# Loads of x from SyncE, attention 2 read in place, neighbour products of a convolution on 32 rows, and two pieces of work moved in TensorE's order

## The chip, the cores and the metric

The kernel runs on one core of a Trainium2 chip. Its engines are TensorE (PE, with its weight loads shown apart as PEld), VectorE (DVE), ScalarE (ACT), GpSimd (POOL) and SyncE (SP, which here only issues DMAs). ACT can issue DMAs too. The metric is the device time of one execution in microseconds (us).

## The reference

The input x holds 32 images of 16 x 16 pixels with 128 channels, in fp32. Three residual layers follow one another. Shapes and constants are cut to what matters here.

```python
x = x + window_attention(group_norm(x, 32 groups))    # 8x8 windows, 16 heads of 8, relative bias + mask
t = tokens(x)                                         # seen as 4 sequences of 1024 tokens
h = layer_norm(layer_norm(t))                         # 8 heads of 16
q_l, k_l = means of 16 neighbours of q and k          # 64 landmarks
attn1, attn2, attn3 = softmax(q @ k_l.T), softmax(q_l @ k_l.T), softmax(q_l @ k.T)
z = attn2.T / (col * row)
for _ in range(6):                                    # Moore-Penrose iteration
    xz = attn2 @ z
    z = 0.25 * z @ (13*I - xz @ (15*I - xz @ (7*I - xz)))
res = conv(v, w_res)                                  # 33 taps along the tokens, one filter for each head
t = t + layer_norm(t) + (attn1 @ z @ (attn3 @ v) + res) @ w_out + b_out
logits = layer_norm(t) @ Wg + bg                      # 8 experts, the best 2 of each token
t = t + sum over both of weight * (silu(a) * g) @ W2  # a, g = halves of h @ W1 + b1
```

The first layer's attention is computed inside windows of 64 pixels, so the 4 windows of an image are independent. In the second layer attention 2 and its pseudo-inverse exist once for each sequence and head, as 64 x 64 matrices.

## The kernel before, in words

The program is written by hand for each engine, in stages with a barrier of all engines between them: window attention, norm statistics, landmarks, value convolution, pseudo-inverse, attention, norm statistics, experts. Each engine runs its own list in order; semaphores tie the lists together. What one stage saves therefore moves all that come after it.

**Window attention** takes 16 steps of two images (k). Each step has four units (u), one for each half image. The stage is a pipeline: in unit n PE does the scores of unit n, the transposes of the outputs of unit n-3 (L245) and of the probabilities of unit n-2 (L226), the values of unit n-2 (L239) and the output projection of n-3 (L250). Between these stand the pieces for later steps: the queries of step k+1 in unit 0 (L189), its keys in unit 0 (L193), the transposes of x of step k+2 in unit 0 (L170), the group means of k+2 in unit 1 (L176) and the group variance of k+2 in unit 2 (L183, function `group_var`), whose result DVE takes at L327.

x of step k+2 goes into the buffer that step k used (`load_x`, L122 to L126). The load waits until PE has transposed the buffer (`xT_ready`) and until POOL has added the output bias to it (`xb_ready`, L511, `residual_bias`). It is issued by ACT, at the start of unit 0 and ahead of `copy_o` (L437, the copy of the transposed outputs that L250 needs) and `copy_p` (L431, the copy of the transposed probabilities that L239 needs):

```python
if a1 and u == 0:
    load_x(act, k + 2, par)
if l3:
    copy_o(act, l3[0], l3[2])
```

SP spreads the keys of the next step into a block-diagonal buffer with 16 DMAs from on-chip memory to on-chip memory (`spread_k`, L128 to L136), after ACT has copied the keys (L423). At the program's start SP issues the constants, and the first instructions that need one of them wait for all nine (`c_loaded`).

**The value convolution** (L973 to L1015) writes the 33 taps as Toeplitz matrices: `toep[:, h, 1, :]` is the block on the diagonal, `toep[:, h, 0, :]` and `toep[:, h, 2, :]` hold what one half image gives to the other. For each of 8 heads and 2 output halves, PE adds two products of 128 rows, 128 columns and 512 values (L995). Only 16 neighbouring tokens reach across, so the neighbour blocks are zero but in one corner. DVE and ACT copy the results out (L1013, L1007).

**The pseudo-inverse** works on 4 groups of 8 slots. At a group's start DVE copies for each slot the right-hand sides y (L1133, two copies) and attention 2 (L1134, into `am`), PE transposes `am` (L1091), and Gram products follow (L1084). Six rounds run over the 8 slots. At its end PE multiplies by `am` again (L1076), and DVE writes the 16 results into y (L1150).

**The experts** sort tokens in 4 chunks of 8, 20, 24 and 12 tiles of 128 tokens. For each chunk ACT normalises rows, PE transposes them (L1532) and takes the logits (L1541), and DVE ranks them (L1692 to L1734, the gap between the best two last). PE counts the chosen tokens (`counts`, L1549 and L1550); DVE turns the counts into slots (L1747 to L1775), and ACT takes the exponential of the gap (`exp`, L1650). POOL scatters the rows to their slots (L1850), SP loads the sorted tiles (L1498), and PE runs 92 expert steps, the first of whose instructions is L1557. The order around the start is written out: PE does all of chunk 1's logits and then `counts(0)` and `counts(1)`.

## Time and profile before

| what | value |
| --- | --- |
| median of 3 runs | 1483.55 us (1480.25 to 1483.78) |
| profiled execution, its own time | 1483.54 us |
| its span, first to last instruction | 1481.8 us |
| mean granted TensorE clock | 0.918 |
| PE busy over the span | 1257.4 us, 85% |
| DVE, ACT, POOL busy | 922.6, 819.3, 748.9 us |
| PE busy in 45 to 402 us (window attention) | 316.82 of 357.00 us |
| PE busy in 617 to 656 us (convolution) | 36.13 of 39.00 us |
| PE busy in 656 to 940 us (pseudo-inverse) | 264.97 of 284.00 us |
| PE busy in 1082 to 1135 us (experts' start) | 22.54 of 53.00 us |

The busy time says which engine is used most, and the lists of waits and the timeline say what it waits for where it stops. A row of the timeline gives the start, the duration, the engine and line, the operation with its output and inputs, and in brackets how long the engine had been idle and what ended that. A group of neighbouring instructions of one kind stands in one row with its count. Each fp32 matrix product but the transposes is recorded as two passes, so the counts of those rows are twice the program's. The profile names the lines of the kernel before.

### The profile page before, as it was taken

The numbers are of one execution on the slowest core, as the hardware profiler recorded it, in microseconds if no ns is written. First come the engines' busy times: TensorE is split into PE (matmuls) and PEld (weight loads), VectorE is DVE, ScalarE is ACT, GpSimd is POOL, SyncE is SP. The second block draws the span as 40 slices with busy tenths as digits, with TensorE's granted clock in tenths as the row PEclk, the third lists the DMA queues.
The fourth block names the chain that finished last, engine by engine and source line by source line (L and its number), as shares of the span: only waits on it lengthen the run. The fifth ranks groups of instructions, "written<-read, shape, count | busy, mean of one in ns | idle before, by whom it ended". The sixth has DMA issues, their size and how long they took to land. (4 is left out here: it accounts for less than half of the span.)

```text
span 1481.8 us, 45417 instructions
## 1 busy us (share of the span) xinstructions
PE 1257.4 (85%) x17502; PEld 1039.1 (70%) x17502; DVE 922.6 (62%) x2366; ACT 819.3 (55%) x1984; POOL 748.9 (51%) x856
## 2 busy tenths in 40 slices
PE   5889898899769999788999999699954889999960
PEld 3566666666558888548898989688853788988950
DVE  2666666677637676226877878699843646555552
ACT  1465655556448888424464545356644766666630
POOL 2343344434387776005564747222217767774575
PEclk9999999999879999799998989799956999999985
DMA  3100000000020000029000000111042334555552
GB/s 44 28 25 23 24 22 26 27 23 20 5 67 27 24 27 24 8 73 257 3 4 3 4 3 4 32 36 37 20 117 79 105 118 131 160 153 142 137 137 62
DMA packets 144593, 83.69 MB, mean 56 GB/s; under 512 B 39248, under 2 KB 139024, under 8 KB 144400
## 3 DMA queue, kind: packets, MB, share of 16 engines
q1 hardware_dynamic: 127760, 59.96, 14.9%
q0 software_dynamic: 8192, 16.79, 3.6%
q10 hardware_dynamic: 8448, 4.20, 1.0%
q8 instruction: 141, 2.31, 0.6%
q14 instruction: 52, 0.43, 0.1%
HBM read 35.82 MB, written 40.89 MB: 52 GB/s over the span
## 5 line engine op out<-in xcount | busy, mean ns | idle before, releaser
L1159 POOL TENSOR_TENSOR pi_base<-pi_wy,pi_lin 128x320 f32<-128x320 f32 x192 | 159.2, 868 | 158.4 <-ACT pi_lin L1124 158.4
L525 POOL TENSOR_TENSOR wa_sc<-wa_sc,wa_mx 128x1024 f32<-128x1024 f32 x64 | 121.7, 1902 | 203.8 <-DVE wa_mx L340 203.8
L1850 POOL DMA_INDIRECT x_sorted<-moe_vn,moe_idx x128 | 131.0, 1024 | 78.3 <-DVE moe_idx L1775 39.9
L1797 DVE SCALAR_TENSOR_TENSOR moe_act<-moe_g,moe_ws,moe_sil 128x256 f32<-128x256 f32 x184 | 80.5, 479 | 125.8 <-ACT moe_sil L1636 123.9
L1858 POOL DMA_INDIRECT moe_gb<-y_sorted,moe_idx x128 | 121.8, 951 | 67.0 <-issue 33.5
L1123 ACT ACTIVATE pi_w<-pi_ps 128x256 f32<-128x256 f32 x192 | 87.2, 454 | 87.9 <-PE pi_ps L1064 87.9
L1139 DVE SCALAR_TENSOR_TENSOR pi_cub<-pi_ps,pi_wy 128x320 f32<-128x320 f32 x192 | 94.4, 492 | 64.0 <-ACT pi_lin L1124 45.1
L1064 PE MATMUL pi_ps<-pi_wy 64*64 64x80 f32 x3072 | 112.5, 230 | 5.2 <-issue 5.2
L334 DVE TENSOR_TENSOR wa_sc<-wa_s,wa_bm 128x512 f32<-128x512 f32 x128 | 82.3, 685 | 53.8 <-PE wa_s L217 53.8
L1070 PE MATMUL pi_ps<-pi_cub,pi_w 64*64 64x80 f32 x3072 | 113.3, 231 | 2.6 <-issue 2.6
L1064 PEld LDWEIGHTS pi_ps<-pi_wy 64*64 64x64 f32 x3072 | 109.7, 134 | 5.7 <-issue 5.6
L1070 PEld LDWEIGHTS pi_ps<-pi_cub,pi_w 64*64 64x64 f32 x3072 | 110.5, 135 | 2.9 <-issue 2.9
L1579 PEld LDWEIGHTS moe_y<-moe_ws,moe_act 128*128 128x128 f32 x736 | 96.6, 193 | 22.0 <-DVE moe_act L1797 17.8
L1579 PE MATMUL moe_y<-moe_ws,moe_act 128*128 128x128 f32 x736 | 98.6, 277 | 14.7 <-DVE moe_yo L1804 14.7
L1124 ACT ACTIVATE pi_lin<-pi_ps 128x320 f32<-128x320 f32 x192 | 99.3, 517 | 0.0
L1565 PE MATMUL moe_a<-moe_xT,moe_ws 128*128 128x256 f32 x368 | 96.9, 386 | 1.4 <-ACT moe_ws L1646 1.4
L239 PEld LDWEIGHTS wa_o<-wa_vx,wa_pT 128*64 128x64 f32 x2048 | 67.7, 138 | 42.2 <-ACT wa_onT L437 30.1
L1569 PE MATMUL moe_g<-moe_xT,moe_ws 128*128 128x256 f32 x368 | 95.1, 381 | 0.0
L239 PE MATMUL wa_o<-wa_vx,wa_pT 128*64 128x18 f32 x2048 | 70.1, 211 | 26.7 <-ACT wa_pT L431 26.6
L1646 ACT ACTIVATE moe_ws<-moe_w_all 128x772 f32 x92 | 78.0, 847 | 23.4 <-issue 23.4
L1144 DVE SCALAR_TENSOR_TENSOR pi_wy<-pi_base,pi_ps 128x320 f32<-128x320 f32 x192 | 81.2, 482 | 5.5 <-PE pi_ps L1070 4.4
L437 ACT ACTIVATE wa_onT<-wa_o 128x128 f32<-128x128 f32 x64 | 17.8, 278 | 115.6 <-PE wa_o L245 83.7
(230 smaller groups left out, 3103.4 us busy)
## 6 DMA issues: line engine op xcount, KB each, us to landing
moe_xr<-x_sorted SPq DMA_DIRECT2D x92, 128.0 KB, 2.6
y_sorted<-moe_yo SPq DMA_DIRECT2D x92, 128.0 KB
wa_x_in<-in_x ACTq DMA_DIRECT2D x16, 256.0 KB, 2.7
wa_kx<-wa_kT SPq DMA_DIRECT2D x256, 16.0 KB
q_scratch<-lm_qs SPq DMA_DIRECT2D x32, 128.0 KB, 1.7
at_qT<-q_scratch SPq DMA_DIRECT2D x32, 128.0 KB, 2.1
out<-keep_t SPq DMA_DIRECT2D x32, 128.0 KB
x_sorted<-pi_zeros SPq DMA_DIRECT2D x2, 1984.0 KB
```

The lines of the kernel that those rows point to most:

```text
L239: m = pe.matmul(o_ps[64 * w:64 * w + 64, c:c + 2 * (HD + 1)], pT[u % 2][:, j, 64 * w:64 * w + 64], vx[k % 2][:, 2 * u + w, j, :, :], start ...
L525: pool.tensor_tensor(sc[u][:, :, :], sc[u][:, :, :], mx[u][:, :].unsqueeze(2).to_broadcast([P, HEADS, E]), ALU.subtract).then_inc(s["sub_d ...
L1064: m = pe.matmul(prod(i, WID)[r, j, :], wy[i][r, j, 0:LM], wy[i][r, j, :], start=True, stop=True)
L1070: m = pe.matmul(prod(i, WID)[r, j, :], w2[i][r, j, :], cub[i][r, j, :], start=True, stop=True)
L1124: act.activation(flat(lin[i]), bank[i][:, 0:LP * WID], ACT.Copy, scale=15.0 / 13.0).then_inc(s[f"lin_done{i}"], 1)
L1139: dve.scalar_tensor_tensor(out=flat(cub[i]), in0=bank[i][:, 0:LP * WID], scalar=-1.0 / 7.0, in1=flat(wy[i]), op0=ALU.mult, op1=ALU.add).th ...
L1159: pool.tensor_tensor(base[i][:, :, :], wy[i][:, :, :], lin[i][:, :, :], ALU.subtract).then_inc(s[f"base_done{i}"], 1)
L1565: m = pe.matmul(a_ps[i % 2][:, f, :], ws[i % WS][:, P * f:P * f + P], xT[i % 2][:, :], start=True, stop=True)
L1569: m = pe.matmul(g_ps[i % 2][:, f, :], ws[i % WS][:, DFF + P * f:DFF + P * f + P], xT[i % 2][:, :], start=True, stop=True)
L1579: m = pe.matmul(y_ps[:, P * b:P * b + P], act_in[i % 2][:, f, P * b:P * b + P], ws[i % WS][:, 2 * DFF + P * f:2 * DFF + P * f + P], start= ...
L1850: pool.indirect_dma_start(out=x_sorted[c][:, :], out_offset=bass.IndirectOffsetOnAxis(ap=idx[:, k, FIRST[c] + T:FIRST[c] + T + 1], axis=0) ...
L1858: pool.indirect_dma_start(out=gb[n % GB][:, :], out_offset=None, in_=y_sorted[c][:, :], in_offset=bass.IndirectOffsetOnAxis(ap=idx[:, k, F ...
```

## The change

There are five edits. SP instead of ACT issues the loads of x, at the start of a step and before the spread of the keys; SP's loop is written out for that. The first two loads stand behind the third of SP's constants. `group_var` moves in unit 2 from behind the scores to behind the transposes. In the convolution each product with the diagonal block is written as two of 64 columns, and each product with a neighbour block as one of 32 rows and 64 columns. The pseudo-inverse reads attention 2 where it lies, without `am`; DVE takes y of the next group slot by slot behind the slot's result. In the experts `counts(0)` goes behind the first logits of chunk 1, and `exp(0)` behind its third normalisation.

ACT's list in the window attention, from the normalisation L445 that ends a step to the exponential L462 in unit 0 of the next, before:

```order
L445 ACTIVATE wa_xn<-wa_xT,wa_gshift,wa_grs 128x8x2x8 x4
L125 DMA wa_x_in<-in_x 128x4x128
L437 ACTIVATE wa_onT<-wa_o 128x2x8x8
L431 ACTIVATE wa_pT<-wa_pt 128x512 x2
L417 ACTIVATE wa_qT<-wa_pr,wa_b_qs 128x512
L462 ACTIVATE wa_sc<-wa_sc 128x1024
```

The same place with the change, where line numbers are 5 higher:

```order
L450 ACTIVATE wa_xn<-wa_xT,wa_gshift,wa_grs 128x8x2x8 x4
L442 ACTIVATE wa_onT<-wa_o 128x2x8x8
L436 ACTIVATE wa_pT<-wa_pt 128x512 x2
L422 ACTIVATE wa_qT<-wa_pr,wa_b_qs 128x512
L467 ACTIVATE wa_sc<-wa_sc 128x1024
```

The load (`wa_x_in`) is gone from ahead of the copy of the outputs (`wa_onT`). PE's list in unit 2 of a step, from the scores (`wa_s`) to the projection of the values (`wa_pr`), before:

```order
L176 MATMUL wa_y<-wa_st,wa_gavg 128x2 x2
L217 MATMUL wa_s<-wa_kx,wa_qT 64x512 x4
L183 MATMUL wa_y<-wa_gsq,wa_gavg 128x2 x2
L245 MATMUL wa_o<-keep_ident,wa_on 128x128
L226 MATMUL wa_pt<-keep_ident,wa_sc 128x128 x8
L202 MATMUL wa_pr<-wa_w_qkv,wa_xn 64x128 x8
```

With the change:

```order
L181 MATMUL wa_y<-wa_st,wa_gavg 128x2 x2
L222 MATMUL wa_s<-wa_kx,wa_qT 64x512 x4
L250 MATMUL wa_o<-keep_ident,wa_on 128x128
L231 MATMUL wa_pt<-keep_ident,wa_sc 128x128 x8
L188 MATMUL wa_y<-wa_gsq,wa_gavg 128x2 x2
L207 MATMUL wa_pr<-wa_w_qkv,wa_xn 64x128 x8
```

The variance (`wa_gsq` times `wa_gavg`) has moved behind both groups of transposes. PE's list at the experts' start, where the last groups of chunk 1 (transposes `moe_tr`, logits `moe_y<-moe_wg`) end, before:

```order
L1541 MATMUL moe_y<-moe_wg,moe_vT 128x8 x4
L1532 MATMUL moe_tr<-keep_ident,moe_vn 128x128 x4
L1541 MATMUL moe_y<-moe_wg,moe_vT 128x8 x8
L1549 MATMUL moe_rt<-moe_chosen,moe_before 128x64
L1550 MATMUL moe_rt<-moe_chosen,moe_ones 128x64
L1549 MATMUL moe_y<-moe_chosen,moe_before 128x160
```

With the change, from the first logits of chunk 1:

```order
L1551 MATMUL moe_y<-moe_wg,moe_vT 128x8 x4
L1559 MATMUL moe_rt<-moe_chosen,moe_before 128x64
L1560 MATMUL moe_rt<-moe_chosen,moe_ones 128x64
L1542 MATMUL moe_tr<-keep_ident,moe_vn 128x128 x4
L1551 MATMUL moe_y<-moe_wg,moe_vT 128x8 x4
```

The counts of chunk 0 (`moe_rt<-moe_chosen`) now come after the first group of chunk 1 instead of the fifth. The diff:

```diff
-        def load_x(act, k, par):
-            at_least(act, s["xT_ready"], k - 1)
-            at_least(act, s["xb_ready"], k - 1)
-            act.dma_start(x_in[par][:, :, :], a["x"][bass.ds(4 * k * P, 4 * P), :].rearrange("(a p) c -> p a c", p=P)
+        def load_x(sp, k, par):
+            at_least(sp, s["xT_ready"], k - 1)
+            at_least(sp, s["xb_ready"], k - 1)
+            sp.dma_start(x_in[par][:, :, :], a["x"][bass.ds(4 * k * P, 4 * P), :].rearrange("(a p) c -> p a c", p=P)
                          ).then_inc(s[f"x_loaded{par}"], 16)
...
             sp.dma_start(ident[:, :], a["ident"]).then_inc(s["c_loaded"], 16)
+            load_x(sp, 0, 0)
+            load_x(sp, 1, 1)
             qkv_b = a["L0_conv_qkv_b"]
...
             def step(sp, k, par, a2, a1):
+                if a1:
+                    load_x(sp, k + 2, par)
                 if a2:
                     spread_k(sp, k + 1, par ^ 1)
-            schedule(sp, step)
+            for k in range(STEPS):
+                step(sp, k, k % 2, k + 1 < STEPS, k + 2 < STEPS)

...
                     scores(pe, k, k % 2, u)
-                if k + 2 < STEPS and u == 2:
-                    group_var(pe, k + 2, n - 3)
                 if n >= 3:
...
                     transpose_p(pe, n - 2)
+                if k + 2 < STEPS and u == 2:
+                    group_var(pe, k + 2, n - 3)
                 if k + 1 < STEPS and u == 0:
...
         def _(act):
-            load_x(act, 0, 0)
-            load_x(act, 1, 1)
             apply_norm(act, 0)
...
                     l1, l2, l3 = lagged(k, par, u, 1), lagged(k, par, u, 2), lagged(k, par, u, 3)
-                    if a1 and u == 0:
-                        load_x(act, k + 2, par)
                     if l3:
...
                 for c_out in range(2):
-                    for c_in in range(2):
-                        m = pe.matmul(conv_ps[h % 2][c_out][:, :, :], toep[:, h, 1 - c_in + c_out, :], v[:, :, c_in, h, :],
-                                      start=(c_in == 0), stop=(c_in == 1))
+                    for half in range(2):
+                        out = slice(64 * half, 64 * half + 64)
+                        pe.matmul(conv_ps[h % 2][c_out][out, :, :], toep[:, h, 1, out], v[:, :, c_out, h, :], start=True, stop=(half == c_out))
+                for c_out in range(2):
+                    rows, out = (slice(96, 128), slice(0, 64)) if c_out else (slice(0, 32), slice(64, 128))
+                    m = pe.matmul(conv_ps[h % 2][c_out][out, :, :], toep[rows, h, 2 * c_out, out], v[rows, :, 1 - c_out, h, :], start=False, stop=True)
                 m.then_inc(s["conv_ready"], 1)
...
         ident, a_all, y_all, crinv = keep["ident"], keep["attn2"], keep["y"], keep["crinv"]
-        am = sb("am", [P, LP, LM])
         at = sb("at", [P, 2, P])
...

+        def own(g, i):
+            n = SLOTS * g + i
+            return a_all[:, n * LP * LM:(n + 1) * LP * LM].rearrange("p (j m) -> p j m", j=LP)
+
         def gram_of(i):
...

-            def apply(i):
+            def apply(g, i):
                 for j in range(LP):
                     for r in HALF:
-                        m = pe.matmul(prod(i, LD)[r, j, :], am[i][r, j, :], wy[i][r, j, LM:WID], start=True, stop=True)
+                        m = pe.matmul(prod(i, LD)[r, j, :], own(g, i)[r, j, :], wy[i][r, j, LM:WID], start=True, stop=True)
                 return m
...
                 for i in range(SLOTS):
-                    pe.wait_ge(s[f"am_ready{i}"], g + 1)
+                    at_least(pe, s[f"z_out{i}"], 2 * g)
                     for b in range(2):
-                        m = pe.transpose(bank[i][:, P * b:P * b + P], am[i][:, 2 * b:2 * b + 2, :].rearrange("p j m -> p (j m)"), ident[:, :])
+                        m = pe.transpose(bank[i][:, P * b:P * b + P], own(g, i)[:, 2 * b:2 * b + 2, :].rearrange("p j m -> p (j m)"), ident[:, :])
                     m.then_inc(s[f"at_ready{i}"], 1)
...
                             pe.wait_ge(s[f"wy_ready{i ^ 1}"], 7 * g + 1)
+                            pe.wait_ge(s[f"y_in{i}"], 2 * (g + 1))
                         square(i).then_inc(s[f"sq_ready{i}"], 1)
...
                     pe.wait_ge(s[f"wy_ready{i}"], 7 * g + 7)
-                    apply(i).then_inc(s[f"z_ready{i}"], 1)
+                    apply(g, i).then_inc(s[f"z_ready{i}"], 1)

...
             dve.memset(zeros[:, :], 0.0).then_inc(s["zeroed"], 1)
+            def take_y(n, i):
+                for hh in range(2):
+                    dve.tensor_copy(wy[i][HALF[hh], :, LM:WID], own_block(y_all, n, hh)[HALF[hh]]).then_inc(s[f"y_in{i}"], 1)
+
+            for i in range(SLOTS):
+                take_y(i, i)
             for g in range(IMGS // SLOTS):
-                for i in range(SLOTS):
-                    n = SLOTS * g + i
-                    for hh in range(2):
-                        dve.tensor_copy(wy[i][HALF[hh], :, LM:WID], own_block(y_all, n, hh)[HALF[hh]]).then_inc(s["y_in"], 1)
-                    dve.tensor_scalar(am[i][:, :, :].rearrange("p j m -> p (j m)"), a_all[:, n * LP * LM:(n + 1) * LP * LM],
-                                      1.0, None, ALU.mult).then_inc(s[f"am_ready{i}"], 1)
                 with dve.Fori(0, ROUNDS) as r:
...
                         dve.tensor_scalar(own_block(y_all, n, hh)[HALF[hh]], prod(i, LD)[HALF[hh]], crinv[HALF[hh], 0:1], None,
-                                          ALU.mult).then_inc(s["z_done"], 1)
+                                          ALU.mult).then_inc(s[f"z_out{i}"], 1)
+                    if g + 1 < IMGS // SLOTS:
+                        take_y(n + SLOTS, i)

...
                 logits(1, g)
+                if g == 0:
+                    counts(0)
                 if g + 2 < groups(1):
                     transpose_rows(1, g + 2)
-            counts(0)
             counts(1)
...
                     copy_rows(1, g - 1)
+                if g == 2:
+                    exp(0)
             copy_rows(1, groups(1) - 1)
-            exp(0)
             exp(1)
```

## Rows read from the trace of the kernel before

**Rows 1.** Waits, 45 to 530 us: engine, line, releaser: total us, times, longest

```profile
ACT wa_onT L437 <- POOL wa_xb L511: 29.2, 12, 2.6
...
PE wa_y L183 <- DVE keep_t L353: 9.0, 13, 0.8
```

**Rows 2.** Timeline of a window-attention step: start, us, engine, line [idle <-releaser]

```profile
292.86 1.02 PE L189 MATMUL wa_pr<-wa_xn,wa_w_qkv 128*128 128x512 f32 x2
...
293.90 0.39 ACTq L125 DMA_DIRECT2D wa_x_in<-in_x  x1
294.50 0.28 ACT L437 ACTIVATE wa_onT<-wa_o 128x128 f32<-128x128 f32 x1 [2.47 <-POOL wa_xb L511]
...
295.42 1.11 PE L239 MATMUL wa_o<-wa_vx,wa_pT 128*64 128x18 f32 x32 [1.53 <-ACT wa_pT L431]
...
297.64 0.60 PE L170 MATMUL wa_xT<-keep_ident,wa_x_in 128*128 128x128 f32 x4
...
298.18 1.09 PE L217 MATMUL wa_s<-wa_kx,wa_qT 64*64 64x512 f32 x8
```

**Rows 3.** DMA issues on the page: count, KB each, us to landing

```profile
wa_x_in<-in_x ACTq DMA_DIRECT2D x16, 256.0 KB, 2.7
```

**Rows 4.** Timeline of the same step, from its unit 2 to the next step

```profile
301.64 8.69 SPq L135 DMA_DIRECT2D wa_kx<-wa_kT  x12
...
304.24 0.29 DVE L347 TENSOR_TENSOR wa_on<-wa_o,wa_rec 128x128 f32<-128x128 f32 x1
...
304.88 0.58 PE L183 MATMUL wa_y<-wa_gsq,wa_gavg 128*128 128x2 f32 x4 [0.69 <-DVE keep_t L353]
...
305.31 0.31 PE L245 MATMUL wa_o<-keep_ident,wa_on 128*128 128x128 f32 x1
...
312.78 1.09 PE L217 MATMUL wa_s<-wa_kx,wa_qT 64*64 64x512 f32 x8
```

**Rows 5.** Timeline of the start: the loads of x and the constants' last landing

```profile
0.72 1.04 ACTq L125 DMA_DIRECT2D wa_x_in<-in_x  x2
...
8.03 0.23 DVE L370 COPY wa_b_vx<-wa_b_v 128x128 f32<-128x128 f32 x1 [3.85 <-DMA keep_nhalf<-in_nhalf]
```

**Rows 6.** Line 995, the convolution: ns min/median/max, first and last start

```profile
L995 PE MATMUL vc_ps<-keep_v,vc_toep x64: 590/606/697, 625.5 to 653.4; 128*128 128x512 f32 x64
```

**Rows 7.** Timeline of the same step: half-width products of unit 2

```profile
306.43 1.09 PE L202 MATMUL wa_pr<-wa_w_qkv,wa_xn 128*64 128x128 f32 x16
```

**Rows 8.** Timeline of the pseudo-inverse between groups 0 and 1

```profile
729.81 5.01 DVE L1150 TENSOR_SCALAR keep_y<-pi_ps,keep_crinv 64x64 f32<-64x64 f32 x16
...
735.50 0.40 DVE L1133 COPY pi_wy<-keep_y 64x64 f32<-64x64 f32 x2
...
735.64 5.18 PE L1091 MATMUL pi_ps<-keep_ident,pi_am 128*128 128x128 f32 x16 [2.60 <-DVE pi_am L1134]
...
740.75 2.52 PE L1084 MATMUL pi_ps<-pi_at 64*64 64x64 f32 x84
```

**Rows 9.** Timeline of the pseudo-inverse's start: first transposes, first Gram products

```profile
656.70 0.44 PE L1091 MATMUL pi_ps<-keep_ident,pi_am 128*128 128x128 f32 x2 [2.68 <-DVE pi_am L1134]
...
661.81 2.41 PE L1084 MATMUL pi_ps<-pi_at 64*64 64x64 f32 x80
```

**Rows 10.** Timeline of the experts' start

```profile
1094.40 0.17 DVE L1734 TENSOR_TENSOR moe_gap<-moe_top 128x8 f32<-128x8 f32 x1
...
1101.73 0.67 PE L1549 MATMUL moe_rt<-moe_chosen,moe_before 128*128 128x64 f32 x2
...
1102.94 0.29 DVE L1747 TENSOR_TENSOR_SCAN moe_incl<-moe_seg,moe_rt 128x64 f32<-128x64 f32 x1 [8.38 <-PE moe_rt L1550]
...
1106.20 1.31 POOL L1850 DMA_INDIRECT x_sorted<-moe_vn,moe_idx  x1 [32.73 <-DVE moe_idx L1775]
...
1131.43 1.25 PE L1557 MATMUL moe_tr<-keep_ident,moe_xr 128*128 128x128 f32 x4 [15.21 <-DMA moe_xr<-x_sorted]
```

**Rows 11.** Waits of the engines from 1120 to 1482 us

```profile
PE moe_tr L1557 <- DMA moe_xr<-x_sorted: 15.2, 1, 15.2
```

## The prediction

> **What bounds the kernel now.** I read four views, in this order. First the busy time of the engines by stage: PE is the busiest engine in every long stage but one, the experts' start, so elsewhere only work or idle time of PE itself counts. Second the list of waits. The reader is to look there for waits that PE's own order doesn't explain: ACT stands 12 times before L437 until POOL's bias sum (29.2 us in all), and PE 13 times before L183 until DVE's residual (9.0 us) [rows 1]. Third the timeline at each edited place, to see which wait ends last there. Fourth the DMA list, for how long a load takes to land. A barrier of all engines ends each stage, so a stage's gain reaches the end whole. Durations are those of the profiled execution, whose own time of 1483.54 us is the median of the runs (1483.55 us); the sum is made against it. A change under 0.3%, some 4.5 us, can't be told from none.
>
> **The loads of x.** Before, the load at the head of ACT's list holds back `copy_o` and `copy_p`: `copy_o` starts at 294.50 after 2.47 us idle, the DMA being issued at 293.90. PE has finished the queries at 292.86 + 1.02 = 293.88, but the values start at 295.42, after 1.53 us idle [rows 2]. With the load on SP, `copy_o` could start 2.47 us earlier, the copies would be done ahead of the queries' end, and the values would follow right behind: up to 1.5 us gained in a step. What is late next? Between values and transposes of x lie 297.64 - 295.42 = 2.2 us [rows 2]; unhindered, the transposes would start at 293.9 + 2.2 = 296.1. They need x of step k+2, which still can't be issued before POOL's sum, about 293.9, and lands 2.7 us after issue [rows 3], at 296.6. So the landing becomes the bound: transposes at about 296.65, not 297.64, and the scores of unit 1 (298.18) move with them. That is 1.0 us. 13 steps have a load behind which a copy waits (14 loads inside the loop, the first without a copy behind it; the waits name 12 [rows 1]). I take 13 x 1.0 = **-13.0 us**. Bounds: the idle time of 1.53 us goes whole, -19.9; half of my value, if SP is late or x lands later, -6.5.
>
> On SP the load stands ahead of the 16 key DMAs. These are issued at 8.69 / 12 = 0.72 us each; the last ends at 310.33, and the scores that need them come at 312.78 [rows 4]. That leaves 2.45 us less their landing. As ACT copies the keys earlier too, SP starts earlier by about what the step loses, so I count nothing; if this cover is gone, the step can't shrink (a rival below).
>
> At the program's start the two loads now stand among SP's constants. On ACT they took 1.04 us to issue, and the first copy on DVE waits for the last constant until 8.03 [rows 5]; that wait heads the chain to the first scores. I take **+1.0 us**, between 0 and 1.3.
>
> **The group variance.** Before, L183 starts at 304.88, 0.69 us late, because DVE adds the residual, and the transposes follow at 305.31. They need only DVE's division L347, which ends at 304.24 + 0.29 = 304.53, that is 0.35 us ahead of L183 [rows 4]. Of these I count 0.2, as the signal from DVE to PE takes some. L183 costs the same 0.43 us (305.31 - 304.88) further back, and PE waits for DVE's answer to it only behind the values. 13 x 0.2 = **-2.6 us**. Bounds: nothing, or the whole wait of 9.0 us [rows 1].
>
> **The convolution.** 64 passes run from 625.5 to 653.4, one each (653.4 - 625.5) / 63 = 0.443 us, so a head of 8 passes costs 3.54 us [rows 6]. With the change a head has 8 passes of 64 columns on 128 rows and 4 of 64 columns on 32 rows. What do two halves cost side by side? In the window attention 16 passes of 64 columns take 1.09 us, 0.068 each [rows 7], while 4 transposes of the full width and as many values take 0.60, 0.15 each [rows 2]: two halves cost what a full one costs. So the diagonal products cost 4 full passes as before. The two neighbour products use other rows and other columns, so they should run side by side too, as the four 64 x 64 tiles of the scores do, 8 passes of 512 values in 1.09 us [rows 2]. That is 6 times 0.443 instead of 8: -0.89 a head, -7.1 in all. Against it stands the change of shape. A pass lasts 0.606 us, 0.16 more than the distance of two starts [rows 6]; if a pass of another shape must wait until the one before is out, a head pays twice 0.16, 2.6 us in all, and -4.5 remain. I take **-5.0 us**. Bounds: -7.1, and +14 if nothing runs side by side (12 passes instead of 8, 8 x 4 x 0.443).
> The Trainium skill, page "TensorEngine Tiling (Array Packing)", section "Key Properties", states that changing the tiling mode, not just the tile, drains TensorE; by that rule the term is the -4.5 us and not the -7.1 us, and no row here shows the two shapes of this product in turn.
>
> **The pseudo-inverse.** Between two groups DVE writes z from 729.81 for 5.01 us (0.63 a slot), then copies y and attention 2; the transposes run at DVE's pace from 735.64, 5.18 us, and the Gram products start at 740.75 [rows 8]. So a slot costs (740.75 - 735.64) / 8 = 0.64 us there. With the change a slot costs DVE 0.63 + 0.40 for the y copies [rows 8], and its transposes may start once z is written. The last z is out at 729.81 + 7 x 1.03 + 0.63 = 737.65, and the transposes of this slot and the copy behind them take about 0.7 (0.44 for transposes [rows 9], the rest for ACT): Gram at 738.35, 2.4 us earlier. Three times: **-7.2 us** (bounds 0 and -8). In the first group the slots came from DVE at 0.64 us too, from 656.70 to the Gram products at 661.81, while a slot's transposes take PE 0.44 [rows 9]; without the wait 8 x 0.2 = **-1.6 us** (bounds 0 and -3, as part of the 2.68 us that PE idles ahead of them could go too). Reading `keep_attn` instead of a copy costs PE nothing: same shape, same type. The added wait for y in round 0 has been met by then, as the copies are done before the Gram products end.
>
> **The experts' start.** DVE has chunk 0's gap at 1094.57, yet PE takes the counts at 1101.73, behind all of chunk 1's logits; DVE's scan starts at 1102.94 after 8.38 us idle, POOL scatters from 1106.20, and PE starts on the first tile at 1131.43 after 15.21 us idle [rows 10]. Now the counts come once the choice is there, about 1093.4, and need 1.2 us (1101.73 to 1102.94); the scan follows DVE's gap at 1094.65. All that hangs on it moves by 1102.94 - 1094.65 = **-8.3 us**. PE's wait of about half a microsecond and the counts now stand ahead of chunk 1's logits, and ACT's exponential with its table load stands ahead of two normalisations; both have PE's 15.2 us of idle time as cover. The wait is the only one of its kind [rows 11], so chunk 1's tiles aren't waited for. Bounds: -8.4, or -5 if chunk 1's later slots hold up POOL.
>
> **Sum.** +1.0 - 13.0 - 2.6 - 5.0 - 7.2 - 1.6 - 8.3 = -36.7 us, hence 1483.5 - 36.7 = 1446.8, that is **1447 us**.
>
> **The rivals.**
> 1. *The load's landing gives the gain back.* If x lands so late that the steps gain half or nothing, and the convolution's shapes cost all they save, 13 - 6.5 + 5 = 11.5 to 18 us are missing: 1458 to 1465. For it: the landing is the new bound by my own working, and SP's queue carries the keys as well. Against: SP is idle when the load is due, and the key DMAs of the step before were issued long ago.
> 2. *All goes through.* No landing bound (-19.9), convolution -7.1, variance -2.6, the rest as above: 1483.5 - 45 = 1438. For it: 2.7 us is a median and the range between 1.0 and 1.53 is narrow. Against: x would have to land within 2.2 us.
> 3. *Tiles wait for each other.* The convolution takes 12 passes a head, +14 instead of -5: 1466. For it: two accumulations share a bank. Against: the tiles of the scores and the halves of the values do run side by side [rows 2, 7].
> 4. *Slower than before: the keys.* Loads and key DMAs share SP's queue. If sharing stretches the issue of a key DMA, the next step's scores wait. The slack is 2.45 us at most [rows 4]; beyond it each 0.1 us an issue costs 1.6 us a step. The other edits save 36.7 - 13.0 = 23.7 us, so the kernel is slower once each of 13 steps grows by 1.8 us: with the slack that is (1.8 + 2.45) / 16 = 0.27 us an issue, 0.99 instead of 0.72. At 1.05 us a step grows by 16 x 0.33 - 2.45 = 2.8 us, and the time is 1483.5 + 13 x (2.8 - 1.8) = 1496. For it: SP has to do both, and in order. Against: x should land at 296.6, and the last 12 of the 16 key DMAs begin at 301.64.
>
> **How the numbers follow.** Forecast (1440 to 1455) 0.60, rival 1 0.16, rival 2 0.12, rival 3 0.05, rival 4 0.05, little effect of everything 0.02. The range that holds 8 in 10 takes in rival 2 and most of rival 1: 1435 to 1463. Faster 0.92, within 0.3% 0.03, slower 0.05.
>
> **What would show it.** Right: L437's wait for POOL gone from the list of waits, each step about 1.2 us shorter; PE waiting for the landing of x ahead of its transposes; head to head 2.7 to 3.1 us in the convolution; Gram products some 8.5 us behind the first z; scatters from about 1098 us of the old count less what was saved before. Wrong: a wait of the scores for the keys, passes of 64 columns one behind the other, or the first tile's wait unchanged.

## The result: 1433.87 us, 13 us below the forecast

The changed kernel takes 1433.87 us (median of 4 runs, 1429.95 to 1434.1), the kernel before 1483.66 us beside it. The ratio is 0.966, with a 95% interval from 0.9635 to 0.9685. That is 49.8 us less, where 36.7 were forecast, and just outside the range, whose low end was 1435 us. The page of the profile after (busy time, share of the span, instructions):

```profile
span 1432.3 us, 45406 instructions
...
PE 1236.2 (86%) x17534; PEld 1025.6 (72%) x17534; DVE 915.4 (64%) x2334; ACT 818.9 (57%) x1984; POOL 748.1 (52%) x856
```

PE is busy 21 us less than before. Where the span went, cut at the starts of the same instructions in both traces (first scores of a step, first product of the convolution, first transposes of the pseudo-inverse, DVE's first instruction in the experts, first tile):

| stretch | before | after | difference | forecast |
| --- | --- | --- | --- | --- |
| start to the first scores | 36.0 | 36.3 | +0.3 | +1.0 |
| step 0 | 21.9 | 25.3 | +3.4 | 0 |
| steps 1 to 13 | 298.8 | 267.1 | -31.7 | -15.6 |
| steps 14 and 15, norms, landmarks, Toeplitz blocks | 268.8 | 267.3 | -1.5 | 0 |
| convolution, to the pseudo-inverse's first transposes | 31.2 | 25.4 | -5.8 | -5.0 |
| pseudo-inverse and attention | 424.8 | 417.6 | -7.1 | -8.8 |
| experts, to the first tile | 49.9 | 41.8 | -8.1 | -8.3 |
| the rest | 350.3 | 351.4 | +1.1 | 0 |

Rounding aside these are the 49.5 us between the spans. One row holds more than the whole miss: steps 1 to 13 gained 16.1 us beyond the forecast, twice what it gave them.

**Inside a step** the chain is the one forecast. The waits from 45 to 530 us:

```profile
ACT wa_onT L442 <- PE wa_o L250: 81.5, 64, 2.4
...
PEld wa_xT L175 <- DMA wa_x_in<-in_x: 14.5, 13, 1.2
...
PE wa_xT L175 <- DMA wa_x_in<-in_x: 3.7, 13, 0.4
```

The wait for POOL of [rows 1] is gone, and in 13 steps PE now waits for x, as the prediction said. The timeline of one step, whose first scores start at 246.41:

```profile
246.41 1.09 PE L222 MATMUL wa_s<-wa_kx,wa_qT 64*64 64x512 f32 x8
...
249.34 0.37 SPq L125 DMA_DIRECT2D wa_x_in<-in_x  x1
249.43 1.01 PEld L244 LDWEIGHTS wa_o<-wa_vx,wa_pT 128*64 128x64 f32 x32 [0.76 <-issue]
...
252.04 0.66 PE L175 MATMUL wa_xT<-keep_ident,wa_x_in 128*128 128x128 f32 x4 [0.22 <-DMA wa_x_in<-in_x]
252.62 1.09 PE L222 MATMUL wa_s<-wa_kx,wa_qT 64*64 64x512 f32 x8
```

The values (L244) no longer start after the 1.53 us of idle time of [rows 2]. The load is issued at 249.34, and the transposes start 2.70 us later. Unit 0 takes 252.62 - 246.41 = 6.21 us. In the kernel before the step of [rows 2] began here:

```profile
290.81 1.09 PE L217 MATMUL wa_s<-wa_kx,wa_qT 64*64 64x512 f32 x8
```

So its unit 0 took 298.18 - 290.81 = 7.37 us, and the step, up to 312.78 [rows 4], 21.97 us. Unit 2 of the changed kernel, the place of the variance:

```profile
258.69 0.29 DVE L352 TENSOR_TENSOR wa_on<-wa_o,wa_rec 128x128 f32<-128x128 f32 x1
...
259.04 0.33 PE L250 MATMUL wa_o<-keep_ident,wa_on 128*128 128x128 f32 x1 [0.40 <-DVE wa_on L352]
...
260.07 0.51 PE L188 MATMUL wa_y<-wa_gsq,wa_gavg 128*128 128x2 f32 x4
```

The transposes start 0.06 us after the end of DVE's division (258.98); before, they started 305.31 - 304.53 = 0.78 us after it, behind L183 [rows 4].

**The clock** makes the difference between a step and 13 of them. Stretches of the kernel before (length; busy time and instructions of PE, PEld, DVE, ACT, POOL; mean granted clock, where 1.00 is 2.4 GHz and 0.50 the other level, 1.2 GHz; DMA share; GB/s): steps 1 to 13 together, then two steps one after the other.

```profile
58.00:356.70 298.70, 265.53 (x3277) 185.42 (x3276) 198.93 (x454) 172.95 (x339) 125.83 (x92) 0.95 0.09 24
...
245.10:267.10 22.00, 19.45 (x254) 13.70 (x252) 15.36 (x35) 13.29 (x27) 9.71 (x8) 1.00 0.10 25
267.10:290.80 23.70, 21.08 (x253) 14.13 (x252) 15.37 (x35) 13.28 (x27) 9.71 (x8) 0.93 0.09 24
```

The same 13 steps of the changed kernel:

```profile
61.60:328.70 267.10, 253.71 (x3278) 177.36 (x3276) 198.74 (x454) 175.06 (x339) 125.96 (x92) 1.00 0.10 27
```

Before, a step with 1.00 took 22.0 us and PE was idle for 2.55 us of it. In 7 of the 13 steps part of it ran at the lower level; six of these took 1.4 to 1.9 us longer and one 3.2. The step behind [rows 2] and [rows 4] was one of the six undisturbed ones. After, every one of the 13 steps takes 20.4 to 20.7 us at 1.00, on average 20.55. So 13 x (21.97 - 20.55) = 18.5 us of the 31.7 are the shorter chain, and 13.2 us are falls of the clock that no longer come.

**The other stages.** The convolution, two heads:

```profile
596.02 1.94 PE L997 MATMUL vc_ps<-keep_v,vc_toep 128*64 128x512 f32 x8 [0.58 <-ACT vc_toep L1007]
...
597.89 1.07 PE L1000 MATMUL vc_ps<-keep_v,vc_toep 32*64 32x512 f32 x4
...
598.89 2.00 PE L997 MATMUL vc_ps<-keep_v,vc_toep 128*64 128x512 f32 x8
```

Eight passes of 64 columns start 1.87 us apart from the four on 32 rows, which is 4 x 0.43 and 0.15 more; the four take 1.00, which is 2 x 0.43 and 0.14 more. So both kinds run side by side, and each change of shape costs about 0.14 us. From the first start to the last end it is 23.6 us, before 28.5 [rows 6]. The rest of that row of the table, 0.9 us, lies behind the convolution: PE idles 1.82 us ahead of the first transposes of the pseudo-inverse, where it idled 2.68 us until DVE's copy [rows 9].

The pseudo-inverse, from the first z of group 0 to the next Gram products:

```profile
692.12 0.60 DVE L1158 TENSOR_SCALAR keep_y<-pi_ps,keep_crinv 64x64 f32<-64x64 f32 x2
692.75 0.41 DVE L1139 COPY pi_wy<-keep_y 64x64 f32<-64x64 f32 x2
...
700.89 1.35 PE L1091 MATMUL pi_ps<-pi_at 64*64 64x64 f32 x40
```

That is 8.77 us, where [rows 8] show 10.94; a slot costs DVE 1.07 us (693.19 to the next). The start, against [rows 9]:

```profile
621.46 1.94 PE L1098 MATMUL pi_ps<-keep_ident,keep_attn 128*128 128x128 f32 x16 [1.82 <-PEq L41]
...
623.33 1.73 PE L1091 MATMUL pi_ps<-pi_at 64*64 64x64 f32 x98
```

The eight slots take 623.33 - 621.46 = 1.87 us, 0.23 each, instead of 5.11. The experts' start, against [rows 10]:

```profile
1051.09 0.66 PE L1559 MATMUL moe_rt<-moe_chosen,moe_before 128*128 128x64 f32 x2 [0.65 <-DVE moe_chosen L1737]
...
1052.28 0.29 DVE L1759 TENSOR_TENSOR_SCAN moe_incl<-moe_seg,moe_rt 128x64 f32<-128x64 f32 x1
...
1055.56 1.31 POOL L1862 DMA_INDIRECT x_sorted<-moe_vn,moe_idx  x1 [24.50 <-DVE moe_idx L1787]
...
1080.92 1.27 PE L1567 MATMUL moe_tr<-keep_ident,moe_xr 128*128 128x128 f32 x4 [10.10 <-DMA moe_xr<-x_sorted]
```

The scan follows the counts by 1.19 us as before, and PE's wait for the first tile falls from 15.21 to 10.10 us: counted from the stage's start the tile comes 8.1 us earlier, and PE's own part of the routing ends 8.1 - 5.1 = 3.0 us earlier.

### The profile page after: what moved, and what is told of

The parts are those of the page before. It is cut to its first block and busy times, and to the rows that moved or that the text cites. A ratio compares the mean times of both kernels' runs of the same rounds, so it can differ in the third digit from the quotient of the medians.

```text
span 1432.3 us, 45406 instructions
## 1 busy us (share of the span) xinstructions
PE 1236.2 (86%) x17534; PEld 1025.6 (72%) x17534; DVE 915.4 (64%) x2334; ACT 818.9 (57%) x1984; POOL 748.1 (52%) x856
## 5 line engine op out<-in xcount | busy, mean ns | idle before, releaser
L1589 PEld LDWEIGHTS moe_y<-moe_ws,moe_act 128*128 128x128 f32 x736 | 97.5, 195 | 21.3 <-DVE moe_act L1809 17.2
L244 PEld LDWEIGHTS wa_o<-wa_vx,wa_pT 128*64 128x64 f32 x2048 | 67.1, 138 | 22.2 <-issue 22.2
L345 DVE TENSOR_REDUCE wa_mx<-wa_sc 128x16 f32<-128x1024 f32 x64 | 78.1, 1220 | 2.2
L436 ACT ACTIVATE wa_pT<-wa_pt 128x512 f32<-128x512 f32 x128 | 69.6, 595 | 15.7 <-PE wa_pt L231 15.7
```

What stands on the lines that cost most here:

```text
L1589: m = pe.matmul(y_ps[:, P * b:P * b + P], act_in[i % 2][:, f, P * b:P * b + P], ws[i % WS][:, 2 * DFF + P * f:2 * DFF + P * f + P], start= ...
```

## The experiments

The question was why steps 1 to 13 gained 31.7 us. Theory A: PE's idle time in a step stands ahead of the falls of the clock, and the change took enough of it away. Theory B: the falls have another cause, such as the load that ACT issues, or come by chance. Clock and length of steps 1 to 13 are told from each run's profiled execution, the time from all its runs.

**x_only.** The loads on SP alone.

```diff
-            load_x(act, 0, 0)
...
-                    if a1 and u == 0:
-                        load_x(act, k + 2, par)
...
+                if a1:
+                    load_x(sp, k + 2, par)
```

> The kernel before with one edit: SP issues the loads of x (loop written out). Theory A: PE's idle time in unit 0 of each step stands ahead of the falls of the granted clock; before, steps 1 to 13 took 298.7 us with a mean granted clock of 0.95, and 13 x 21.97 = 285.6 us had all been like the step that I read. With the idle time gone, the falls go too: a step of 21.97 - 1.1 = 20.9 us, steps 1 to 13 near 272 us at 1.00, the time near 1457 us. Theory B: the falls come from something else (the wait for the variance, or the place in the program) and stay: steps 1 to 13 near 298.7 - 14.3 = 284 us at 0.95, the time near 1470 us.

Measured: 1464.03 us, ratio 0.985 (0.9822 to 0.9878). Steps 1 to 13:

```profile
61.70:338.20 276.50, 259.49 (x3277) 180.98 (x3276) 198.78 (x454) 175.83 (x339) 125.91 (x92) 0.98 0.10 26
```

Ten steps take 20.8 to 21.0 us, as forecast for the chain (-1.1 us), three take 22.5. Most of the falls go, not all: nearer to A's 272 than to B's 284 us. This edit alone gives 22.3 us of the 31.7.

**var_only.** The group variance moved alone, nothing else.

> The kernel before with one edit: the group variance behind the transposes in unit 2. Theory A (the idle time of unit 0 brings the falls): the falls stay, 0.2 to 0.37 us a step go, steps 1 to 13 near 295 us at 0.95, the time near 1479 us. Theory B (the wait ahead of the variance brings them): the falls go, steps 1 to 13 near 281 us at 1.00, the time near 1466 us.

Measured: 1479.86 us, ratio 0.9959 (0.9935 to 0.9982). Steps 1 to 13:

```profile
61.50:354.00 292.50, 263.14 (x3277) 183.14 (x3276) 199.01 (x454) 172.20 (x339) 125.83 (x92) 0.96 0.09 25
```

Six steps take 21.4 to 21.9 us, about 0.4 less, and seven of 13 are still longer by some 1.7 us. So the wait ahead of the variance alone isn't what brings the falls.

**fill.** The kernel before with more work for PE in its wait.

```diff
+            if k != 0:
+                pe.matmul(pr_ps[:, :], w_qkv[:, 0:P], xn[:, :, :], start=True, stop=True)
             pe.matmul(pr_ps[:, :], w_qkv[:, 0:P], xn[:, :, :], start=True, stop=True).then_inc(s["q_ready"], 1)
```

> The kernel before, in which PE computes the queries' projection twice from step 1 on (two more passes of 512 values, the same result), so that 1.02 of the 1.53 us in which it waits for ACT in unit 0 are filled. No wait is taken away. Theory A (idle time brings the falls): fewer falls, steps 1 to 13 between 286 and 292 us at 0.98 to 1.00, the time 1470 to 1477 us, faster than before with more work. Theory B: the falls stay, 299 us or more, the time 1484 us or more.

Measured: 1480.41 us, ratio 0.9968 (0.9946 to 0.9991). Steps 1 to 13:

```profile
63.60:352.30 288.70, 267.04 (x3307) 185.89 (x3306) 198.92 (x455) 173.04 (x339) 125.03 (x92) 0.99 0.09 25
```

With two passes more in each step the 13 steps are 10 us shorter. An undisturbed step still takes 22.0 us, so nothing became faster by itself; only two steps are longer instead of seven. In this execution step 0 took 27.6 us at a low clock, which gave 5.7 us back. The median of all ten runs lies 4.1 us under the kernel before beside it (1484.48) and above A's 1470 to 1477, so A was right here in the direction and not in the size. The mean granted clock of the ten runs is 0.918 to 0.925 (median 0.921), of 17 runs of the kernel before 0.912 to 0.921 (median 0.916), so the direction isn't that of one execution. This is a plain sign for A: the same loads, issued by ACT, ACT's same wait, only PE less idle.

**wait_kept.** The changed kernel, in which ACT waits for POOL's sum again, without the load.

```diff
+                    if a1 and u == 0:
+                        at_least(act, s["xb_ready"], k + 1)
                     if l3:
                         copy_o(act, l3[0], l3[2])
```

> The changed kernel, but ACT waits for POOL's bias sum at the start of unit 0, as it did ahead of its load; the load itself stays on SP. Theory A (the wait, not the issue on ACT, costs the time, and idle time brings the falls): PE idles about 0.9 us again ahead of the values, a step takes 20.55 + 0.45 = 21.0 us at full clock, and some falls come back: steps 1 to 13 between 273 and 283 us at a clock under 1.00, the time 1440 to 1450 us. Theory B (it was the issue on ACT's queue): 267 to 269 us at 1.00, the time near 1434 us.

Measured: 1436.49 us, ratio 0.967 (0.9645 to 0.9695). Steps 1 to 13:

```profile
58.50:331.10 272.60, 251.87 (x3281) 178.79 (x3280) 198.94 (x455) 172.27 (x339) 125.94 (x92) 1.00 0.10 27
```

The step is 20.96 us, as expected of A for its length. But no falls came back in this execution, where A expected some: a wait of this size, with the variance moved, was not enough. And of the 1.1 us that the loads on SP save, the wait itself explains only about 0.4; the rest is the time that ACT spent on issuing behind it (in [rows 2] 0.6 us lie between the issue at 293.90 and the copy at 294.50). Here ACT's copy follows the end of POOL's sum by 0.19 us, in the kernel before by 0.85.

**both_waits.** As before, and the variance in its old place.

> The changed kernel with both waits back: ACT waits for POOL's bias sum ahead of its copies, and the group variance stands in its old place; the loads stay on SP. Theory A (it is PE's idle time in a step, of whatever cause, that brings the falls of the clock): a step of 20.96 + 0.37 = 21.3 us at full clock, and falls in some steps, as in the kernel with the loads on SP alone, which has about the same idle time (20.9 us and 3 falls): steps 1 to 13 between 279 and 285 us. Theory B (a load issued by ACT brings the falls): none, steps 1 to 13 near 277 us at 1.00.

Measured: 1447.54 us, ratio 0.976 (0.9716 to 0.9803). Steps 1 to 13:

```profile
64.00:340.70 276.70, 252.68 (x3277) 178.03 (x3276) 198.72 (x455) 172.19 (x339) 125.39 (x92) 1.00 0.10 26
```

In the profiled execution B's number came: 21.3 us a step and no falls. Its runs scatter in two groups, though, two near 1444 us with a mean clock over the whole span of 0.931 and 0.932, two near 1451 us with 0.926 and 0.924. Where the lower clock of the latter two fell no trace shows, so this alone decides nothing.

**x_early.** The changed kernel with idle time added and nothing else: PE transposes x ahead of the values, so that it waits for the landing there.

```diff
+                if k + 2 < STEPS and u == 0:
+                    transpose_x(pe, k + 2, k % 2)
                 if 0 <= n - 2 < N:
                     values(pe, n - 2)
...
-                if k + 2 < STEPS and u == 0:
-                    transpose_x(pe, k + 2, k % 2)
```

> The changed kernel, in which PE transposes x of step k+2 ahead of the values instead of behind the keys' projection, so that it stands idle until x has landed: about 2.5 us more in unit 0 of 13 steps, at loads that SP issues. At full clock a step takes 20.55 + 2.5 = 23.1 us, steps 1 to 13 300 us, the time near 1467 us. Theory A (idle time brings the falls): falls in more than half of the steps, 1.6 us each, steps 1 to 13 between 310 and 325 us, the time 1477 to 1492 us. Theory B: no falls, 300 us, 1467 us.

Measured: 1483.95 us, ratio 1.0 (0.9976 to 1.0024), all that the change had gained and more in this stage. The wait, and then steps 1 to 13 and one of the steps:

```profile
64.07 0.66 PE L175 MATMUL wa_xT<-keep_ident,wa_x_in 128*128 128x128 f32 x4 [2.65 <-DMA wa_x_in<-in_x]
```

```profile
58.30:378.40 320.10, 277.14 (x3281) 187.43 (x3280) 198.48 (x455) 175.25 (x339) 126.08 (x92) 0.92 0.09 23
...
81.40:107.50 26.10, 22.67 (x256) 15.19 (x260) 15.10 (x35) 13.44 (x28) 9.66 (x8) 0.87 0.08 21
```

An undisturbed step takes 22.7 to 23.0 us; ten of the 13 take 24.3 to 26.1. With SP issuing the loads and PE idle by 2.65 us the falls are back in more steps than before. All ten runs agree: their mean granted clock is 0.912 to 0.918, where the four of the changed kernel have 0.929 to 0.933. Together with the fill this settles the direction for A: idle time put in brings falls, work put in takes some away, and falls come with either issuer of the loads.

How much idle time a step can hold before a fall comes isn't settled. In the profiled executions, the idle time of PE in an undisturbed step and the number of the 13 steps with a fall were: changed kernel 1.0 us, none; xb_first_before (below) 1.0, one; x_only 1.3, three; wait_kept 1.6, none; fill 1.7, two; both_waits 1.9, none; var_only 2.2, seven; before 2.55, seven; x_early 3.3, ten. So idle time is not all that decides, and what else does is open.

**rest_only.** The convolution, the pseudo-inverse and the counts of the changed kernel, with the window attention left as before.

> The kernel before with the convolution, the pseudo-inverse and the counts of the changed one, the window attention left as it was. If the parts add: 5.75 us from the convolution and the start behind it, 9.65 from the pseudo-inverse, 8.2 from the experts' start, 23.6 us together, the time near 1461 us, and the window attention has its 22.98 us a step and its falls of the clock. If the parts depend on the window attention (through the clock), the sum is off by more than 3 us. The attention after the pseudo-inverse, which lost 2.5 us to a lower clock with the change, should lose them here too if the pseudo-inverse is the cause.

Measured: 1462.25 us, ratio 0.9851 (0.9827 to 0.9875), 20.9 us less than the kernel before beside it (1483.13), where the parts sum to 23.6. Steps 1 to 13 took 298.7 us again, with falls in six steps. Step 0 took 25.7 us here, with the very instructions of the kernel before, which took 21.9: the +3.4 us of step 0 in the profile after belong to that execution, not to the change. The attention, from the last z of the pseudo-inverse to DVE's first instruction in the experts, took 142.1 us here (927.55 to 1069.61), where it takes 141.6 before and 144.1 after. Its clock, in 140 us of it in rest_only and in all 144 of the changed kernel:

```profile
930.00:1070.00 140.00, 120.78 (x1984) 103.86 (x1984) 122.91 (x238) 75.65 (x131) 32.84 (x62) 0.93 0.11 33
```

```profile
895.00:1039.00 144.00, 122.92 (x1984) 105.87 (x1984) 122.72 (x237) 75.64 (x130) 33.58 (x64) 0.90 0.11 32
```

So the earlier end of the pseudo-inverse doesn't by itself bring that loss of 2.5 us; it goes with a lower clock. Nor is it one execution's: of the seven profiles in which both the window attention and the pseudo-inverse are changed, six show 143.9 to 144.4 us and one, of best (below), 142.1; the five with the old pseudo-inverse show 141.6 to 141.7. The cause is open.

**xb_first.** The landing of x is what is left in unit 0. POOL's sum is moved ahead of the subtraction that it stood behind.

```diff
+                    if a2 and u == 3:
+                        residual_bias(pool, k + 1, par ^ 1)
                     subtract_max(pool, k, u)
...
-                    if a2 and u == 3:
-                        residual_bias(pool, k + 1, par ^ 1)
```

> The changed kernel with POOL's bias sum for step k+1 placed ahead of its last subtraction in step k, where it has nothing to wait for, so that SP can issue the load about 1.7 us before the step begins and x lands ahead of its transposes. Theory A (the landing of x is the bound that is left in unit 0): PE no longer waits ahead of L175, unit 0 goes from 6.25 to about 5.85 us, a step from 20.55 to about 20.15, the time near 1429 us. Theory B (PE's own order is the bound, the wait only fills a pause that is there anyway): a step stays at 20.55 us, the time at 1434 us.

Measured: 1424.95 us, ratio 0.9604 (0.9585 to 0.9623). Steps 1 to 13, and the transposes of one step, with the values ahead of them:

```profile
60.60:321.10 260.50, 250.79 (x3277) 178.35 (x3276) 198.68 (x454) 175.15 (x339) 125.96 (x92) 1.00 0.11 28
```

```profile
243.90 1.11 PE L244 MATMUL wa_o<-wa_vx,wa_pT 128*64 128x18 f32 x32
...
246.13 0.60 PE L175 MATMUL wa_xT<-keep_ident,wa_x_in 128*128 128x128 f32 x4
246.66 0.66 PE L222 MATMUL wa_s<-wa_kx,wa_qT 64*64 64x512 f32 x4
```

No wait for x is left; the transposes follow the values by 2.23 us, the 2.2 us that the prediction took from [rows 2]. A step takes 20.02 us, 0.13 less than A expected, and the kernel is 8.9 us faster than the changed one by the medians.

**xb_first_before.** That one move in the kernel before.

> The kernel before with that one move on POOL alone; ACT still issues the loads. Theory A (the wait for the sum costs most, its issue on ACT a little): ACT's wait of 2.47 us goes, unit 0 is bound by PE or by ACT's 0.4 us of issue, a step takes 20.6 to 21.0 us at full clock with few falls, steps 1 to 13 270 to 278 us instead of 298.7, the time 1454 to 1463 us. Theory B (the issue on ACT is what costs): a step stays near 22 us, the falls stay, the time above 1475 us.

Measured: 1457.13 us, ratio 0.9811 (0.9784 to 0.9838). Twelve of the 13 steps take 20.4 us, less than with the loads on SP alone (20.9), as x is also landed in time; one step fell to a low clock and took 25.2. Moving the work that the load waits for does more than moving the load: 26.0 us less than the kernel before beside it, where x_only has 20.5.

**conv_alt.** Every second head with its neighbour products first, so that the shape changes half as often.

```diff
+                if h % 2 == 0:
+                    whole(True)
+                    m = neighbours(False)
+                else:
+                    neighbours(True)
+                    m = whole(False)
```

> The changed kernel, with the neighbour products ahead of the diagonal ones in every second head, so that the shape of the tiles changes 8 times instead of 16 in the convolution. Theory A (each change of shape makes PE wait for the pass before, about 0.14 us): the convolution takes 8 x 0.14 = 1.1 us less, 22.5 instead of 23.6 us from the first start to the last end. Theory B (the 0.14 us belongs to something else, such as the row groups of 32): it stays at 23.6 us. The time moves by about 1 us, which only the trace can tell.

Measured: 1434.32 us, ratio 0.9658 (0.9627 to 0.9689). The first heads:

```profile
597.16 1.94 PE L999 MATMUL vc_ps<-keep_v,vc_toep 128*64 128x512 f32 x8 [0.58 <-ACT vc_toep L1021]
599.02 1.97 PE L1006 MATMUL vc_ps<-keep_v,vc_toep 32*64 32x512 f32 x8
600.92 3.78 PE L999 MATMUL vc_ps<-keep_v,vc_toep 128*64 128x512 f32 x16
```

Eight passes on 32 rows now stand together, and behind them sixteen of 64 columns: 600.92 - 599.02 = 1.90 us for the eight, which is 4 x 0.43 and a single pause. The convolution takes 22.6 us from first start to last end, 1.0 less. The change of shape is what costs the 0.14 us.

**best.** The last two together, on the changed kernel.

> The changed kernel with POOL's bias sum ahead of its last subtraction and the neighbour products ahead of the diagonal ones in every second head. The two gains touch different stages and add: 1424.95 - 1.1 = 1423.9 us. If they don't add, it lies at 1425 us or above; the difference is within what the runs scatter, so the trace decides: a step of 20.02 us and a convolution of 22.6 us.

Measured: 1423.84 us, ratio 0.959 (0.9556 to 0.9623). The trace shows a step of 20.02 us and, from the convolution's first product to the pseudo-inverse, 24.4 instead of 25.4 us. This version beats both kernels; against xb_first the 1 us lies within the scatter of the runs.

## Why the prediction was wrong in size and right in its chain

- **The step that failed: "13 x 1.0 = -13.0 us", and with it "13 x 0.2 = -2.6 us".** The step was read once, from 290.81 to 312.78 us, and taken 13 times. It was an undisturbed one. Thirteen steps took 298.7 us, 22.98 each, and not 13 x 21.97 = 285.6. The missing 13.1 us stood in the profile in the row of that stretch (clock 0.95). They were idle time's second price: part of a step at the lower clock. The sum had no term for it. When the idle time went, the price went with it, so -31.7 us was measured for -15.6, beyond even the two lower bounds together (-28.9). Of the 16.1 us that the forecast lacks there, 13.2 are the falls and 2.9 the chain (18.5 for 15.6).
- **The chain itself.** PE now waits for the landing of x, 2.70 us after issue, as forecast; the chain gives 1.1 us a step for 1.0 (x_only), and the variance 0.3 to 0.4 for 0.2. The hand-over from DVE to PE was overcharged at 0.15 us; it took 0.06.
- **The start:** +0.3 for +1.0. The two loads among the constants were mostly covered.
- **The convolution:** 28.5 to 23.6 us is -4.9 for -5.0; the other 0.9 us of its row belong to the start of the pseudo-inverse. Two changes of shape a head at 0.14 us make 2.2 us, near the 2.6 that were set against the 7.1. The rule in the Trainium skill, page "TensorEngine Tiling (Array Packing)", section "Key Properties", that a change of the tiling mode drains TensorE, agrees with these rows.
- **The pseudo-inverse:** -2.17 us three times for -2.4, as a slot costs DVE 1.07 and not 1.03 us, and -3.2 for -1.6 in the first group. The 0.44 us that the prediction took for a slot's transposes was the duration of one pair that stood alone; one behind the other a slot takes 0.23. Together 9.7 us from its first transposes to its last z, for 8.8.
- **The experts' start:** -8.1 for -8.3, by the steps named.
- **The rivals.** The landing did become the bound, and gave nothing back. The second rival's time (1438) is nearest, but not for its reason: the landing does bind, and the gain beyond the forecast came from the clock. The convolution's passes don't wait for each other, and the keys never held up the scores.
- **What the forecast put at nothing and the profile after shows longer:** step 0 (+3.4) belongs to the execution, as rest_only shows; the 13 profiles have it at 21.2 to 27.6 us. The last tiles (+1.1) are about what these profiles scatter (the other twelve have 349.6 to 351.2 us there). The attention (+2.5) is longer in six of the seven profiles with both changes, at a lower clock; why is open.

## What to carry to other kernels

Before multiplying a step by its count, divide the stretch by the count: if the mean step is longer than the one that was read, look at the granted clock of both before anything else. An idle time of PE that is spread over a loop has two prices, the wait and the part of the work that then runs at the lower clock, so closing it can pay twice. Work put into the gap can pay too, but little: 4.1 us of 1484 here. And where a load waits for its buffer, look at the engine that frees the buffer: moving that work forward by one place gave more than moving the load to a free queue.

## What the runs showed of the hardware that was not expected

The granted clock fell to its lower level in steps that, undisturbed, have PE busy for 19.45 of 22.0 us, the longest idle time in them being 1.81 us; most falls cost about 1.7 us. In the changed kernel's steps of 20.5 us with the same work it did not fall. In the kernel before, 13 x 2 passes more made the 13 steps 10 us shorter in the profiled execution. The Trainium skill, page "TensorE: Matmul & The Clock Gate", section "What's actually happening", says of the clock gate that the throttled state is the default and that activity releases it. In their profiled executions fill (two steps with a fall instead of seven) and x_early (ten instead of none) agree with this, one from each side.
